# GpSimd's 416 of the 1024 softmax-denominator columns given to VectorE in a 16-head attention loop

**Profile.** How to read it: one execution, slowest core, us unless ns; L and a number is a source line. 1 busy time by engine, 2 the same in 40 slices (tenths; PEclk the granted TensorE clock), 3 DMA queues, 4 the chain that set the end, 5 groups by cost and what they waited for, 6 DMA issues and landing times. The chain is left out here.

```text
span 2416.5 us, 37994 instructions
## 1 busy us (share of the span) xinstructions
PE 2304.9 (95%) x12683; PEld 1239.7 (51%) x12683; DVE 1802.8 (75%) x3165; ACT 1550.3 (64%) x2182; POOL 1026.2 (42%) x901
## 2 busy tenths in 40 slices
PE   5899798989999999999999999999999999999996
PEld 2688696545444444444444444444444444444445
DVE  7788614777887888787878888888788878876663
ACT  0377334757776777677767777777677677765551
POOL 5100011005454445454455454545445545557880
PEclk8899899979999999999999999999999999999997
DMA  1000114520000000000000000000000000000002
GB/s 69 0 1 1 55 43 152 216 103 14 14 14 16 23 18 12 17 24 14 14 17 23 19 12 19 23 14 16 14 23 19 12 24 18 14 16 27 18 7 87
DMA packets 81755, 75.04 MB, mean 31 GB/s; under 512 B 4856, under 2 KB 65048, under 8 KB 81184
## 3 DMA queue, kind: packets, MB, share of 16 engines
q1 hardware_dynamic: 81568, 72.67, 9.2%
HBM read 41.71 MB, written 30.95 MB: 30 GB/s over the span
## 5 line engine op out<-in xcount | busy, mean ns | idle before, releaser
L1282 POOL TENSOR_TENSOR den<-den,p_ring 128x416 f32<-128x416 f32 (+1 forms) x800 | 949.3, 1190 | 825.2 <-ACT p_ring L1443 825.2
L1443 ACT ACTIVATE p_ring<-banks_d 128x1024 f32<-128x1024 f32 (+1 forms) x816 | 827.7, 1022 | 145.2 <-PE banks_d L1303 112.8
L1551 DVE TENSOR_TENSOR den<-den,p_ring 128x608 f32<-128x608 f32 (+1 forms) x800 | 824.6, 1041 | 39.4 <-ACT p_ring L1443 35.0
L1317 PE MATMUL banks_d<-p_ring,v 128*64 128x512 f32 (+1 forms) x3264 | 827.1, 610 | 0.0
L1527 DVE CUSTOM_DVE_ANT_0 rise<-banks_d,rise 128x512 f32<-128x512 f32 x672 | 462.3, 688 | 244.2 <-PE banks_d L1340 240.7
L1453 ACT ACTIVATE rise<-banks_d 128x512 f32<-128x512 f32 x672 | 401.4, 597 | 232.1 <-PE banks_d L1340 231.4
L1303 PE MATMUL banks_d<-q,kk 64*128 64x512 f32 x3264 | 533.4, 402 | 0.0
L1303 PEld LDWEIGHTS banks_d<-q,kk 64*128 64x128 f32 x3264 | 300.0, 186 | 99.8 <-ACT p_ring L1443 29.2
L1317 PEld LDWEIGHTS banks_d<-p_ring,v 128*64 128x64 f32 (+1 forms) x3264 | 182.8, 135 | 320.4 <-issue 238.6
L1303 PE MATMUL banks_d<-q,kl 64*128 64x512 f32 x1632 | 327.2, 391 | 0.0
L1340 PE MATMUL banks_d<-ahead,q 64*128 64x512 f32 x1344 | 305.9, 444 | 6.4 <-DVE q L1540 3.0
(11 more groups left out here) (251 smaller groups left out, 2224.0 us busy)
## 6 DMA issues: line engine op xcount, KB each, us to landing
v_scratch<-v_stage SPq DMA_DIRECT2D x100, 256.0 KB, 2.0
v<-v_scratch SPq DMA_DIRECT2D x96, 256.0 KB
o_scratch<-o_raw SPq DMA_DIRECT2D x8, 512.0 KB, 4.1
o_all<-o_scratch SPq DMA_DIRECT2D x8, 512.0 KB, 7.4
up<-in_c_fc SPq DMA_DIRECT2D x8, 256.0 KB, 2.8
down<-in_c_proj SPq DMA_DIRECT2D x8, 256.0 KB, 3.2
ctxT<-in_ctxT SPq DMA_DIRECT2D x1, 1602.0 KB, 11.8
ctxT<-in_ctxT SPq DMA_DIRECT2D x1, 1600.0 KB, 8.3
```

The costliest lines, as they stand in the source:

```text
L1282: pool.tensor_tensor(acc, acc, new, ALU.add).then_inc(den_pool, 1)
L1317: last = pe.matmul(o_banks[rows, h, :], v[0:keys, ci % VRING, t % 4, rows], p_ring[0:keys, G % RING, head * BANK:(head + 1) * BANK], start ...
L1443: act.activation(p_ring[0:keys, G % RING, :].rearrange("p (b n) -> p b n", b=2), s_banks[0:keys, 2 * h:2 * h + 2, :], ACT.Exp, scale=scale ...
L1551: dve.tensor_tensor(acc, acc, new, ALU.add).then_inc(den_vector, 1)
```

**Starting point.**

- measured time, median of 3: 2415.89 us (2414.97 to 2420.35)
- profiled execution, its own time: 2418.18 us
- span of its trace: 2416.5 us
- TensorE matmul busy: 2304.9 us, 95%
- VectorE busy: 1802.8 us, 75%
- ScalarE busy: 1550.3 us, 64%
- GpSimd busy: 1026.2 us, 42%
- L1282 GpSimd, add to `den`, 416 columns, x800: 949.3 us, mean 1190 ns
- L1551 VectorE, add to `den`, 608 columns, x800: 824.6 us, mean 1041 ns
- L1443 ScalarE, exponential, x816: 827.7 us, mean 1022 ns
- L1527 VectorE, running maximum, x672: 462.3 us, mean 688 ns

**Reference program.**

```python
q = (xn @ w_q).reshape(B, SQ, NUM_HEADS, DIM_HEAD)
k, v = jnp.split(context @ w_kv, 2, axis=-1)
...
scores = jnp.einsum('bqhd,bkhd->bhqk', q * SCALE, k)
attn = jax.nn.softmax(scores, axis=-1)
out = jnp.einsum('bhqk,bkhd->bqhd', attn, v).reshape(B, SQ, INNER)
```

**Patch.** GpSimd's program in the loop of pairs is removed. VectorE's `gather` copies (first tile) or adds all 1024 columns of each group. TensorE's final sum and ScalarE's reuse of a ring buffer no longer wait for GpSimd's semaphore. The order of every other instruction is kept.

```diff
-SPLIT = 608
...
-        @block.gpsimd
-        def _(pool):
-            for p in range(PAIRS):
-                for n in range(GROUPS):
-                    G, t, h, ci, keys = group(p, n)
-                    acc, new = den[0:keys, p % 2, h, SPLIT:NQ], p_ring[0:keys, G % RING, SPLIT:NQ]
-                    pool.wait_ge(p_ready, G + 1)
-                    if t == 0:
-                        if p >= 2:
-                            pool.wait_ge(aux_full, full["sums", p - 2])
-                        pool.tensor_copy(acc, new).then_inc(den_pool, 1)
-                    else:
-                        pool.wait_ge(den_pool, G - 1)
-                        pool.tensor_tensor(acc, acc, new, ALU.add).then_inc(den_pool, 1)
...
                 pe.wait_ge(den_vector, GROUPS * p + GROUPS)
-                pe.wait_ge(den_pool, GROUPS * p + GROUPS)
...
                     act.wait_ge(den_vector, G - RING + 1)
-                    act.wait_ge(den_pool, G - RING + 1)
...
             def gather(p, n):
                 G, t, h, ci, keys = group(p, n)
-                acc, new = den[0:keys, p % 2, h, 0:SPLIT], p_ring[0:keys, G % RING, 0:SPLIT]
+                acc, new = den[0:keys, p % 2, h, :], p_ring[0:keys, G % RING, :]
```

More of the change, by code:

```diff
@@ L1235, in many_heads @@
         names = ("aux_full", "aux_act", "aux_dve", "keys_rounded", "q_rounded", "rise_ready", "minus_ready", "s_ready", "p_ready",
-                 "pv_done", "den_vector", "den_pool", "max_found", "inverted", "o_copied")
+                 "pv_done", "den_vector", "max_found", "inverted", "o_copied")
         (aux_full, aux_act, aux_dve, keys_rounded, q_rounded, rise_ready, minus_ready, s_ready, p_ready,
-         pv_done, den_vector, den_pool, max_found, inverted, o_copied) = (core.sem(n) for n in names)
+         pv_done, den_vector, max_found, inverted, o_copied) = (core.sem(n) for n in names)
         v_in = [core.sem(f"v_in{i}") for i in range(VRING)]
```

**Predicted.** The prediction took TensorE to bound the loop of pairs, delayed by VectorE's longer adds: 45 us over about 90 periods, less some 5 us from GpSimd's silence, giving 2456 us, range 2420 to 2486.

**Outcome.** New time over old: 1.0178, so slower.

The kernel after took 2459.07 us (median, 2457.82 to 2462.56), against 2415.61 us for the kernel before in the same comparison: a ratio of 1.0178 with a 95% interval of 1.016 to 1.0196, some 43 us slower. The profiled execution spans 2456.1 us; in part 5 of its page the add is now L1533 and the running maximum L1509, and each row gives busy us, mean ns, and idle time before.

A forecast was written before the change was run, and what follows sets the result against it.

The forecast's parts named there:

- TensorE sets the loop's time, and VectorE reaches it through the aux banks: Loop of pairs: TensorE busy 197.45 of 200 us; its aux banks are refilled only after VectorE's running maximum or key split.
- The add takes 1.22 us each time: VectorE's whole 1024-column add: 1.22 us every time, adding 0.18 us to the mean of some 700 adds.
- The long adds of before were contention with GpSimd: VectorE's 608-column adds of 1.27 us, against 0.79 elsewhere: read as contention with GpSimd for the same buffers, expected to go.
- VectorE rises to 88% busy: VectorE in the loop: from 80% to about 88% busy with the longer adds, still fitting on average.
- A dense part of each period of four tiles loses about 0.5 us, for 45 us in all: Seven of eight pairs, about 90 periods: some 0.9 us added, 0.4 absorbed by TensorE's slack, 0.5 left on its path.
- Some 5 us come back from GpSimd's silence: Loop of pairs: some 5 us off the 45 us, for waits that end sooner once GpSimd is silent.
- The last pair does not move: The last of the eight pairs, which has no maxima, should keep its time.
- The strongest way to the other side, 2406 us: Vanished contention shortens adds holding TensorE, longer ones fill VectorE's idle 20%, TensorE's gaps close by a third; faster: chance 0.14.

**Why the prediction came out right, and which of its terms did not.**

**TensorE sets the loop's time, and VectorE reaches it through the aux banks: held.** The change made the kernel 43 us slower (ratio 1.0178, 1.016 to 1.0196; forecast 2456 us, measured 2459.07 us). VectorE is busy 168 of 200 us after the change, so it is not full. The main cause is the place of a few longer adds to the softmax denominator: VectorE works through its program in order, and TensorE may refill the aux banks (the two PSUM banks of the search for maxima and of the key projection) only after two instructions that stand in a gapless chain behind adds. One is the last running maximum ahead of the tail reduction in every fourth tile; its chain of two adds and two maxima became 0.26 us longer, and so did TensorE's way to the refill. The other is the split of the projected keys behind two adds, which take 2.35 us in place of 1.94. With the adds of that fourth tile alone cut back to 608 columns the kernel took 2421.71 us, a ratio of 1.0016: nearly the whole net loss for a quarter of the adds. The same cut in the second tile of four left it at 2455.67 us, a ratio of 1.0157. And with all 1024 columns kept and only the key split moved ahead of the add next to it, it took 2441.6 us. A cause in VectorE's total work would have given the same return for either tile and none for the move. These two places are not the only ones: with all adds at 608 columns the kernel took 2400.98 us, some 20 us less than with the fourth tile's alone, so the other adds cost that much too.

**The add takes 1.22 us each time: held.** It measured 1219 ns in the mean, and the unequal lengths of before, mostly 0.79 and 1.27 us, became one.

**The long adds of before were contention with GpSimd: held, but not "for the same buffers".** With 608 columns and GpSimd silent the add took 786 ns, against 1044 ns in the mean before. The shift diagonals, which VectorE makes between two pairs, read and write no buffer that GpSimd touches in this loop, and they were slowed as well, from 687 to 1047 ns. The Trainium skill's page SBUF — State Buffer, section SBUF: two separate sides, says that VectorE and GpSimd share one pair of ports under an exclusive lock, which a VectorE instruction with two SBUF inputs contends for. By that rule the adds and the diagonals, with two SBUF inputs, should suffer, and the running maximum, with one input in PSUM, should not. The trace agrees: the diagonals went from 1047 to 687 ns when GpSimd fell silent, and the running maximum kept its length (688 and 686 ns).

**VectorE rises to 88% busy: missed, 84% in the stretch read.** The prediction added whole instruction lengths to a share of busy time. The longer period also spreads the work over more time (662 adds in the same 1600 us, before 681), and what contention no longer costs other VectorE instructions comes off: 28 diagonals alone fell from 27.7 to 17.5 us.

**A dense part of each period of four tiles loses about 0.5 us, for 45 us in all: right place, near in size, but not even.** Between the crossings from pair to pair the periods grew by 48 us in the traces. The 56 periods with a tail reduction have 34 us of it; most of them grew from 17.74 to 18.35 us, by 0.6 us. The others grew by 0.1 to 0.7 us, but for six (the tiles 4 to 7 of a pair), which grew by 1.3 us. The 0.4 us that TensorE's slack was to absorb was an estimate; of the 0.9 us added, 0.6 us reached TensorE's period. The two halves of that were separated: one shortened add ahead of the last maximum brought it to 18.05 us, the moved key split to 18.07 us, and both adds of that tile shortened to 17.76 us.

**Some 5 us come back from GpSimd's silence: the term that failed in size, and in place.** With VectorE's adds left at 608 columns and GpSimd silent, the kernel took 2400.98 us, a ratio of 0.9934 (0.9917 to 0.9951), so the silence by itself returned 16 us; against that kernel the 416 added columns cost 1.0246 times, about 59 us. Part of these 16 us is already in the 45 us, since the prediction counted the adds from the lengths that contention had given them. What it missed is the crossing between pairs: while GpSimd was adding, the four shift diagonals took 3.96 us and the add behind them 1.66 us, without it 2.50 and, at 1024 columns, 1.22 us; behind them stands the key split that TensorE waits for. In the trace after the change this place returned 7.4 us. So the parts are 48 us of growth and 7.4 us back against the prediction's 45 and 5; the rest of the 41 us by which the loop grew in the traces is clock. The prediction spoke only of waits that end sooner and named none of them, so that the 5 us came near is luck.

**The last pair does not move: held.** Twelve key periods of it took 172.0 us before and 171.9 us after.

**The strongest way to the other side, 2406 us, did not happen.** Its own sum gives 2408 us, since a third of TensorE's gaps (2.5 us in 200, over a loop of some 1790 us) is between 7 and 8 us. It failed although half of its mechanism is real: the vanished contention did shorten instructions that TensorE waits for. The lengthened adds did not all fall into VectorE's idle time.

**What to carry to other kernels.**

When work moves from a side engine to one that is busy 80% of the time, its average room decides little: walk the order of its instructions and see which stand right ahead of something that releases a buffer to the bounding engine. An instruction that releases a buffer goes ahead of one that nobody waits for soon; here swapping two instructions returned 0.8% with the work unchanged. Weigh the contention that ends with the side engine separately, at the serial places first (here the diagonals, the add and the key split between pairs), since it may be hidden inside the net result.

**What the runs showed of the hardware beyond the expected.**

At some pair crossings TensorE's granted clock falls to half, from 2.4 to 1.2 GHz. In the trace in which GpSimd was nearly silent in the last three tiles of each pair, the clock as a share of 2.4 GHz (third value from the end) is 0.50 from 1701.70 to 1704.80 us, although TensorE had been busy without a gap from 1688 us on, and it is at 1.00 again from 1705.50 us (view by stretches):

```profile
1698.00:1701.00 3.00, 3.00 (x16) 1.22 (x13) 0.35 (x1) 2.21 (x3) 1.27 (x2) 1.00 0.00 0
...
1702.20:1704.80 2.60, 2.60 (x11) 1.34 (x11) 0.63 (x2) 1.55 (x4) 1.06 (x1) 0.50 0.07 21
...
1705.50:1708.00 2.50, 2.50 (x20) 1.41 (x18) 0.98 (x3) 1.17 (x3) 1.07 (x1) 1.00 0.00 0
```

Such a fall costs about 1.5 us: in the kernel before, the period behind the crossing took 20.25 us with it and 18.74 without. The fall came at all seven crossings with GpSimd nearly silent in the last three tiles, at two of the kernel before, at four after the change, and at two with all adds short and GpSimd silent. At the start of the loop the clock was at half until 547.6 us in the trace of before and until 542.3 us after the change, and the first two periods took 27.4 and 25.0 us. The two more falls and this difference nearly cancel, so of the 41 us that the loop grew by in the traces less than 1 us is clock. What decides whether a fall comes is open: in two of these kernels (GpSimd nearly silent in the last three tiles, and all adds short) TensorE has no gap before the shift diagonals, and the fall comes seven times in one and twice in the other. Each count is from one profiled execution.
